# The front of a graph-attention and expert kernel: edges turned on PE, W.a as PE products, loads on two queues

### What is the reference?

```python
x = x + gnn(_layernorm(x), stack([src, dst]), W1, a_src1, a_dst1, b1, W2, a_src2, a_dst2, b2)
x = x + ffn(_layernorm(x)[None], phi, ln_g, ln_b, w1, b1, w2, b2)[0]

def gat_layer(x, W, a_src, a_dst, bias, src, dst, heads, out_c, concat):
    h = (x @ W).reshape(n, heads, out_c)
    al_s = einsum('nhc,hc->nh', h, a_src)
    al_d = einsum('nhc,hc->nh', h, a_dst)
    e = leaky_relu(al_s[src] + al_d[dst], 0.2)
    ex = exp(e - segment_max(e, dst)[dst])
    alpha = ex / (segment_sum(ex, dst)[dst] + 1e-16)
    return segment_sum(h[src] * alpha, dst) + bias
# layer 1: 8 heads x 96, then elu; layer 2: 1 head x 768
```

### Which lines change?

- The edges are loaded in rows of 125 contiguous integers, cast, and transposed by PE; DVE copies the result from PSUM.
- W1 and the first layer's a come on ACT's queue. PE transposes W1 block by block, ACT copies the blocks out, and PE multiplies them with a masked form of a; the products of POOL and reductions of DVE are gone.
- The tile of a source node is found by rounding instead of nine comparisons. The keys are made ahead of the statistics.
- ACT normalises x, with -mean·rstd as bias.
- W2 is loaded a second time, early, into a scratch tile; the second layer's W2·a (POOL products, ACT sums) is made beside the counting loop, and the copy of W2 for the projection is loaded behind the rows of the first head-halves.
- The window is 40 nodes wide, so a counting product has 400 columns. A group is still eight chunks of 125 edges. PE's counting loop itself is as before.

```diff
@@ -25,8 +25,10 @@
 NGROUP = 40
 ECH = EDGES // NGROUP // NP
 PER_PAIR = NGROUP // (NT // 2)
-WIN = 50
-NWIN = NODES // WIN
+WIN = 40
+NWIN = -(-NODES // WIN)
+CHUNKS = NGROUP * ECH
+ROUND = 12582912.0
 SLOPE = 0.2
...
-        AVEC = [at(WK + 3036 + 768 * s, 2, HALF) for s in range(2)]
         BST = at(WK + 4600, NT, 2, 6, parts=NP)
-        SRCI = at(F_OFF, NGROUP, ECH, parts=NP, dtype=I32)
-        DSTI = at(F_OFF + 320, NGROUP, ECH, parts=NP, dtype=I32)
-        SRCF = at(F_OFF + 640, NGROUP * ECH, parts=NP)
+        W1T = at(0, KD, D)
+        RAWI = [at(4608 + 375 * r, 3, NP, dtype=I32) for r in range(2)]
+        RAWF = [at(5358 + 375 * r, 3, NP) for r in range(2)]
+        AV = at(7540, 128, parts=2 * KD)
+        W2S = at(0, KD, D)
+        AW2 = [at(4608 + D * r, D) for r in range(2)]
+        AVEC = [at(WK + 3036 + 768 * r, D) for r in range(2)]
+        ACOL = at(SM + 690, 2 * KD)
+        MASK = at(SM + 714, KD, HEADS)
+        A1 = at(SM + 762, KD, 2 * HEADS)
+        W2C = at(SM + 858, KD, 2)
+        NB = at(SM + 870, NT, parts=NP)
+        SRCF = at(F_OFF + 640, CHUNKS, parts=NP)
         DSTF = at(F_OFF + 960, NGROUP, ECH, parts=NP)
-        TA = at(F_OFF + 1280, NGROUP * ECH, parts=NP)
-        KEYB = at(F_OFF + 1600, NGROUP * ECH, parts=NP)
+        TA = at(F_OFF + 1280, CHUNKS, parts=NP)
+        KEYBH = at(F_OFF + 1600, NGROUP, ECH, parts=NP, dtype=F16)
...
-            for v, a in ((SRCI, src), (DSTI, dst)):
-                sp.dma_start(v, a.rearrange("(g p j) -> p g j", p=NP, j=ECH)).then_inc(edges_in, 16)
-            for v, a in zip(AVEC, (a_dst1, a_src1)):
-                sp.dma_start(v.rearrange("p f c -> p (f c)"), a.rearrange("h c -> (h c)")[None, :].to_broadcast([128, D])).then_inc(avec_in, 16)
-            for k in range(KD):
-                sp.dma_start(W1A[:, k, :, 0:HALF], W1[128 * k:128 * k + 128, :].rearrange("p (f c) -> p f c", f=2)).then_inc(w1_in, 16)
+            for r, a in enumerate((src, dst)):
+                sp.dma_start(RAWI[r][:, 0:2, :], a[0:2 * 128 * NP].rearrange("(a p e) -> p a e", a=2, p=128)).then_inc(edges_in, 16)
+                sp.dma_start(RAWI[r][0:64, 2, :], a[2 * 128 * NP:EDGES].rearrange("(p e) -> p e", p=64)).then_inc(edges_in, 16)
             for a, b in ROWS:
                 sp.dma_start(X[a:b, :, :], x.rearrange("(t p) d -> p t d", p=NP)[a:b, :, :]).then_inc(x_in, 16)
             sp.dma_start(B1C[1:HC + 1, :], b1.rearrange("(h c) -> c h", c=HC), allow_slow_non_contiguous=True).then_inc(b1col_in, 16)
-            sp.wait_ge(h1_psum, NT)
-            for k in range(KD):
-                sp.dma_start(W2A[:, k, :, 0:HALF], W2[128 * k:128 * k + 128, :].rearrange("p (f c) -> p f c", f=2)).then_inc(w2_in, 16)
+            sp.wait_ge(wa_psum, 1)
+            sp.dma_start(W2S, W2.rearrange("(k p) d -> p k d", p=128)).then_inc(w2s_in, 16)
             for v, a in zip(AVEC, (a_src2, a_dst2)):
-                sp.dma_start(v.rearrange("p f c -> p (f c)"), a[0:1, :].to_broadcast([128, D])).then_inc(avec2_in, 16)
+                sp.dma_start(v, a[0:1, :].to_broadcast([128, D])).then_inc(avec2_in, 16)
...
-            sp.wait_ge(wa2_ready, 2 * KD)
             spread_al(1)
             sp.wait_ge(rows_zero, 5)
             spread_rows(0)
             spread_rows(1)
+            sp.wait_ge(h1_psum, NT)
+            for k in range(KD):
+                sp.dma_start(W2A[:, k, :, 0:HALF], W2[128 * k:128 * k + 128, :].rearrange("p (f c) -> p f c", f=2)).then_inc(w2_in, 16)
...
+            c.step(g.memset(MASK, 1.0))
+            c.step(g.affine_select(out=MASK, in_=MASK, compare_op=ALU.is_ge, fill=0.0, base=0, pattern=[[128, KD], [-HC, HEADS]], channel_multiplier=1))
+            g.affine_select(out=MASK, in_=MASK, compare_op=ALU.is_ge, fill=0.0, base=HC - 1, pattern=[[-128, KD], [HC, HEADS]], channel_multiplier=-1).then_inc(mask_ready, 1)
...
-            pool.wait_ge(avec_in, 32)
-            pool.wait_ge(w1_in, 16 * KD)
-            for k in range(KD):
-                for q in range(2):
-                    if k:
-                        pool.wait_ge(wa_ready, 2 * k + q - 1)
-                    g.tensor_tensor(AW[q], W1A[:, k, :, 0:HALF], AVEC[q], ALU.mult).then_inc(aw_ready, 1)
-            pool.wait_ge(wa_ready, 2 * KD)
             g.memset(H1[:, :, :, 0:1], 1.0).then_inc(h1_ones, 1)
-            pool.wait_ge(xhat_ready, NT)
-            pool.wait_ge(w2_in, 16 * KD)
+            pool.wait_ge(w2s_in, 16)
             pool.wait_ge(avec2_in, 32)
             for k in range(KD):
                 for q in range(2):
                     n = 2 * k + q
-                    if n >= len(AW2):
-                        pool.wait_ge(wa2_ready, n - len(AW2) + 1)
-                    g.tensor_tensor(AW2[n % len(AW2)], W2A[:, k, :, 0:HALF], AVEC[q], ALU.mult).then_inc(aw2_ready, 1)
-            pool.wait_ge(wa2_ready, 2 * KD)
+                    if n >= 2:
+                        pool.wait_ge(wa2_ready, n - 1)
+                    g.tensor_tensor(AW2[q], W2S[:, k, :], AVEC[q], ALU.mult).then_inc(aw2_ready, 1)
             pool.wait_ge(neg_ready, 1)
...
+            for r, v in enumerate((a_dst1, a_src1)):
+                act.dma_start(AV[KD * r:KD * r + KD, :], v.rearrange("h c -> (h c)").rearrange("(k p) -> k p", p=128)).then_inc(av_in, 16)
+            for k in range(KD):
+                act.dma_start(W1A[:, k, :, 0:HALF], W1[128 * k:128 * k + 128, :].rearrange("p (f c) -> p f c", f=2)).then_inc(w1_in, 16)
+            def weights_turned(n, w):
+                act.wait_ge(wT_psum, n + 1)
+                a.copy(w[:, n % KD, :], ps[:, 2 * (n % 2):2 * (n % 2) + 2, 0:HALF]).then_inc(wT_ready, 1)
+            for n in range(KD):
+                weights_turned(n, W1T)
+            act.wait_ge(wa_psum, 1)
+            a.copy(W1A[:, :, :, HALF:HALF + HEADS], ps[:, 4, 0:2 * KD * HEADS].rearrange("p (k f h) -> p k f h", f=2, h=HEADS)).then_inc(wa_ready, 1)
             act.wait_ge(var_ready, 1)
             a.activation(STD, STD, ACT.Sqrt).then_inc(std_ready, 1)
-            def x_turned(t, s):
-                act.wait_ge(xT_psum, t * 2 + (s + 1) + 1)
+            act.wait_ge(nb_ready, 1)
+            def normalise(i):
+                a.activation(XH[i % 2], X[:, i, :], ACT.Identity, scale=RSTD[:, i:i + 1], bias=NB[:, i:i + 1]).then_inc(xhat_ready, 1)
+            def x_turned(i):
+                act.wait_ge(xT_psum, i + 2)
                 for f in range(2):
-                    last = a.copy(XT[s][:, 3 * f:3 * f + 3, :], ps[:, f, 0:375].rearrange("p (a b) -> p a b", b=NP))
+                    last = a.copy(XT[i % 2][:, 3 * f:3 * f + 3, :], ps[:, f, 0:375].rearrange("p (a b) -> p a b", b=NP))
                 last.then_inc(xT_ready, 1)
-            def features_out(t, s):
-                act.wait_ge(h1_psum, t * 2 + (s + 1))
+            def features_out(i):
+                act.wait_ge(h1_psum, i + 1)
                 act.wait_ge(h1_ones, 1)
                 for f in range(2):
-                    a.copy(H1[:, bass.ds(t * 2 + s, 1), 4 * f:4 * f + 4, 1:HC + 1].rearrange("p o h c -> p (o h) c"),
-                           ps[0:NP, 4 + 2 * s + f, 0:HALF].rearrange("p (h c) -> p h c", c=HC))
-                a.copy(ALSC[:, bass.ds(t * 2 + s, 1), :].rearrange("p o h -> p (o h)"), ps[0:NP, 5 + 2 * s, HALF:HALF + 8])
-                a.copy(ALDC[:, bass.ds(t * 2 + s, 1), :].rearrange("p o h -> p (o h)"), ps[0:NP, 4 + 2 * s, HALF:HALF + 8]).then_inc(h1_stored, 1)
-            with act.Fori(0, NT // 2) as t:
-                x_turned(t, 0)
-                features_out(t, 0)
-                x_turned(t, 1)
-                features_out(t, 1)
+                    a.copy(H1[:, i, 4 * f:4 * f + 4, 1:HC + 1], ps[0:NP, 4 + 2 * (i % 2) + f, 0:HALF].rearrange("p (h c) -> p h c", c=HC))
+                a.copy(ALSC[:, i, :], ps[0:NP, 5 + 2 * (i % 2), HALF:HALF + 8])
+                a.copy(ALDC[:, i, :], ps[0:NP, 4 + 2 * (i % 2), HALF:HALF + 8]).then_inc(h1_stored, 1)
+            def second_vector(n):
+                act.wait_ge(aw2_ready, n + 1)
+                a.activation(AW2[n % 2], AW2[n % 2], ACT.Identity, accum_out=W2C[:, n // 2, n % 2:n % 2 + 1]).then_inc(wa2_ready, 1)
+            normalise(0)
+            normalise(1)
+            for i in range(NT):
+                x_turned(i)
+                if i + 2 < NT:
+                    normalise(i + 2)
+                features_out(i)
+                if i >= 2:
+                    for n in range(3 * (i - 2) // 2, 3 * (i - 1) // 2):
+                        second_vector(n)
             act.wait_ge(als_psum, 1)
             a.copy(ALDR.rearrange("p (a n) -> p a n", n=NP), PST(0, NT, 4)[0:HEADS]).then_inc(als_stored, 1)
-            def second_vectors(first, last):
-                for n in range(first, last):
-                    act.wait_ge(aw2_ready, n + 1)
-                    w = AW2[n % len(AW2)]
-                    a.activation(w, w, ACT.Identity, accum_out=W2A[:, n // 2, n % 2, HALF:HALF + 1]).then_inc(wa2_ready, 1)
```

(129 more changed lines are left out.)

### What does the profiler show before the change?

How to read it: one execution, slowest core, us unless ns; L and a number is a source line. 1 busy time by engine, 2 the same in 40 slices (tenths; PEclk the granted TensorE clock), 3 DMA queues, 4 the chain that set the end, 5 groups by cost and what they waited for, 6 DMA issues and landing times.

```text
span 2479.1 us, 22864 instructions
## 1 busy us (share of the span) xinstructions
PE 1783.5 (72%) x8951; PEld 779.7 (31%) x8951; DVE 829.5 (33%) x1378; ACT 481.4 (19%) x687; POOL 347.6 (14%) x272
## 2 busy tenths in 40 slices
PE   0799377788999988867677667676676666665766
PEld 0455233345656534312222222222222222121222
DVE  3888899996323311301100110111111111110102
ACT  0011578877241011201000010010010010000000
POOL 4000677776142000000000000000000000000000
PEclk9999688978899999888888888889888888887888
DMA  5000211111140120199999999999999999999997
GB/s 118 1 0 1 78 48 52 53 57 47 48 111 15 68 85 0 47 425 424 424 425 418 425 425 425 425 414 423 425 423 425 425 423 425 425 425 425 425 419 307
DMA packets 133968, 647.98 MB, mean 261 GB/s; under 512 B 19142, under 2 KB 22214, under 8 KB 133873
## 3 DMA queue, kind: packets, MB, share of 16 engines
q1 hardware_dynamic: 133873, 646.65, 64.6%
HBM read 638.80 MB, written 3.98 MB: 259 GB/s over the span
## 4 chain that ended last, share of the span: by engine, by line
DMA 45%; PE 29%; DVE 6%; ACT 4%; issue 3%; SPq 1%; POOL 0%; DVEq 0%; ACTq 0%
DMA arena<-in_L_ffn_w_dram 44%; PE ps L1655 6%; PE ps L1468 5%; PE ps L1623 5%; PE ps L1518 4%; PE ps L1432 2%; PE ps L1381 2%; ACT ps L639 1%; DVE arena L1029 1%; DVE ps L988 1%; SPq L461 1%; PE ps L1546 1%; ACT arena L630 1%; DMA arena<-row_dram 1%; PE ps L1396 1%
## 5 line engine op out<-in xcount | busy, mean ns | idle before, releaser
L1623 PE MATMUL ps<-arena 128*32 128x512 f32 x2304 | 350.7, 755 | 228.4 <-DMA arena<-in_L_ffn_w_dram 226.2
L1655 PE MATMUL ps<-arena 128*32 128x384 f32 x3072 | 356.0, 620 | 190.0 <-DMA arena<-in_L_ffn_w_dram 190.0
L1381 PE MATMUL ps<-arena 125*97 125x313 f32 x640 | 230.1, 506 | 55.3 <-DVE arena L1029 49.3
L1260 DVE SCALAR_TENSOR_TENSOR arena<-ps,arena 125x384 f32<-125x384 f32 x160 | 98.9, 618 | 503.2 <-PE ps L1583 501.0
L1655 PEld LDWEIGHTS ps<-arena 128*32 128x32 f32 x3072 | 108.4, 133 | 421.9 <-DMA arena<-in_L_ffn_w_dram 241.8
L528 POOL TENSOR_TENSOR arena<-arena 125x626 f32<-125x626 f32 x160 | 221.3, 1406 | 45.4 <-ACT arena L630 38.2
L1623 PEld LDWEIGHTS ps<-arena 128*32 128x32 f32 x2304 | 78.2, 129 | 453.9 <-DMA arena<-in_L_ffn_w_dram 256.2
L570 POOL COPY arena<-arena 128x384 f32<-128x384 f32 x14 | 6.7, 506 | 1176.6 <-PE ps L1623 1049.8
L1205 DVE RECIPROCAL arena<-ps 128x1 f32<-128x1 f32 x8 | 1.3, 168 | 501.2 <-PE ps L1546 501.2
L1381 PEld LDWEIGHTS ps<-arena 125*97 125x97 f32 x640 | 113.4, 191 | 156.8 <-DVE arena L1029 65.9
L1029 DVE SCALAR_TENSOR_TENSOR arena<-ps,arena 125x626 f32<-125x626 f32 x160 | 128.3, 804 | 29.5 <-ACT ps L639 29.5
(11 more groups left out here) (205 smaller groups left out, 1534.4 us busy)
## 6 DMA issues: line engine op xcount, KB each, us to landing
arena<-in_L_ffn_w_dram SPq DMA_DIRECT2D x384, 1536.0 KB, 15.8
arena<-in_x_dram SPq DMA_DIRECT2D x2, 3360.0 KB
arena<-al_dram SPq DMA_DIRECT2D x16, 313.0 KB, 3.9
arena<-row_dram SPq DMA_DIRECT2D x16, 312.5 KB, 3.6
arena<-in_L_gnn_W_dram SPq DMA_DIRECT2D x12, 384.0 KB, 6.1
arena<-row_dram SPq DMA_DIRECT2D x16, 273.4 KB, 4.2
out_dram<-arena SPq DMA_DIRECT2D x5, 672.0 KB
arena<-in_L_ffn_phi_dram SPq DMA_DIRECT2D x1, 3072.0 KB, 29.5
```

What stands on the lines that cost most here:

```text
L1381: last = m.matmul(OUTB[:, f, :], H1[:, k, b % HEADS, :], PR[u % 3][:, HS2 * f:HS2 * f + HS2], start=(k == 0), stop=(k == NT - 1))
L1623: last = m.matmul(ps[32 * q:32 * q + 32, j, :], XGS[:, k, q, PSLOT * b:PSLOT * b + 32], RG[slot][:, q, 512 * j:512 * j + 512], start=(u == ...
L1655: last = m.matmul(ps[32 * q:32 * q + 32, 3 + f, 0:HALF], HTS[:, 2 * k + j, q, PSLOT * b:PSLOT * b + 32], RG[slot][:, q, D * j + HALF * f:D ...
```

### What were the times without the change?

| | |
|---|---|
| median of three runs | 2479.41 us (2478.7 to 2481.97) |
| time of the profiled execution | 2480.8 us |
| its span in the profile | 2479.1 us |
| PE, DVE, ACT, POOL busy | 72%, 33%, 19%, 14% |
| granted TensorE clock, mean | 0.879 |

### What did the forecast say?

The serial head up to the counting loop's end was to shrink, the last 1434 us of expert-weight stream (DMA share 1.00) only to move: 2479.4 - 23 (start) - 14 (loop) - 3 (behind) = 2439 us, between 2424 and 2456.

### Faster or slower?

Faster: a run takes 1.3% less time than it did.

| | before | after |
|---|---|---|
| median | 2480.44 us (four runs, 2478.7 to 2481.97) | 2447.26 us (four runs, 2445.65 to 2448.32) |
| span in the profile | 2479.1 us | 2446.4 us |
| granted TensorE clock, mean | 0.879 | 0.873 |

The ratio after to before is 0.9866, with a 95% interval of 0.9854 to 0.9879: 33 us faster.

What follows compares the result with a forecast made beforehand.

Steps and rivals of the forecast that it cites:

- The start of the loop: Serial head: counting loop should start near 54 us instead of 77.8, some 23 us earlier.
- the contiguous rows and the second queue: Head loads: some 6.5 MB at 213 GB/s take about 30 us, so x lands near 33 to 35 us.
- W.a as PE products: Head: W.a becomes PE work running under the load of W1 and x; no separate size given.
- The counting loop: Counting products of 400 columns fall from 80.2 to about 66 us; the loop loses about 14 us.
- PE would end last: Counting loop: both engines nearly full, DVE's one-hots and sums shrink too, so PE ends last; loop loses about 14 us.
- hidden behind PE: Counting loop: POOL's products beside it can slow DVE a little, hidden behind PE; no cost counted.
- The one-hots: Counting loop, DVE: one-hots of 86.8 us lose about 17 us.
- Behind the loop: After the loop: second layer's vector no longer between the rows, but DVE's maxima set the pace; 3 us at most.
- The strongest way to the other side: Counting: a 1000-edge group reaching over 40 nodes or more makes all 32 windows counted, about 7100 us; slower 0.02.

### Why was the prediction right in its total and wrong in the loop?

**Main cause.** The kernel got 33 us faster mainly because its serial head got 22.1 us shorter: the first one-hot starts at 55.7 us instead of 77.8, and everything behind waits for it. Of that, 12.9 us are x arriving earlier, and this comes from the edge load. The 32-byte pieces of the kernel before moved at 26 GB/s, with the DMA engines 0.46 busy (2 to 14 us), and what stood behind them on SyncE's queue waited: the load of dst held the queue for 6.11 us and the broadcast load behind it for 6.21 more (0.59 where the edges come in rows), so that x was issued at 18.4 us. With the edges in rows x is issued at 3.3 us. With only the pieces put back, dst held the queue for 13.55 us and x landed at 41.7 instead of 32.8 us; the kernel took 0.9909 of the kernel before, against 0.9866. With the edges in rows but W1 and the two broadcast loads on SyncE's queue ahead of x, as in the kernel before, it landed at 33.5, so 12.2 us hang on the form of the edge load.

The 22.1 us are read from one execution. In three other kernels with the same work up to the loop (POOL's products left out, the window back at 50 nodes, or both), x was there at 30.8 to 31.3 us and the loop started at 50.9 to 51.5, which is 26 to 27 us earlier than before.

**The start of the loop: predicted 23 us earlier, measured 22.1.** x was forecast for 33 to 35 us and came at 32.8. The forecast argued from bytes over full DMA engines (0.98 busy at 213 GB/s from 20 to 45 us), and gave the contiguous rows and the second queue a part in it together. The bytes and the rows were right. What had held x back lay ahead of that stretch, though, where the engines were not half busy. The second queue had little or no part: with W1 back on SyncE's queue x came at 32.6 us. The Trainium skill, "DMA: Bandwidth & Descriptors", section "Issuing engines are not separate DMA queues", says that issuing from several engines only saves the sequencer's time to issue, and that this is usually small beside the transfer. The first half agrees here (32.6 against 32.8 us). The second half does not hold for a load that stands behind others in pieces: the 160 KB of dst held the queue for 13.55 us and were there at 22.2, while src, just ahead of it and of the same form, held it for 0.36.

**From x to the loop: 9.2 us saved, of 32.1.** The ten tiles of statistics run without W.a's reductions between them, from 45.7 to 64.4 us before and from 32.8 to 47.2 now, 4.3 us less. The keys and most of the window preparation are made before x lands and DVE no longer normalises the first tiles, so from the end of the statistics to the first one-hot it is 8.5 us instead of 13.5, a wait for the square root included. W.a as PE products, forecast to run under the loads, was not quite hidden: the 72 products took 14.5 us at a granted clock of 0.54, nearly all of them at the 1.2 GHz level, after 7.2 us of transposes at 1.00 and a long idle time before those. ACT takes the square root behind its copy of W.a, with a table load of 1.28 us between them, and DVE waited 4.3 us for it. In the three other kernels with this head the products took 12.2 to 12.5 us and the wait was 1.0 to 2.1 us. With W1 ahead of x on one queue it was 0.3 us and the loop started at 52.7; the whole kernel was no faster by it (0.9869 of the kernel before, against 0.9866).

**The counting loop: predicted 14 us shorter, measured 3.5.** The forecast let PE's counting products lose 14 us with their columns, and the loop with them, as PE would end last. This is the step that failed, twice.
- The first error was to call the slowing of DVE by POOL's products (those for the second layer's attention vector, moved beside the loop) "hidden behind PE". They cost 10.4 us: with them left out the loop took 162.3 us instead of 172.7, and the kernel 0.9832 of the kernel before instead of 0.9866; at a window of 50 nodes they cost 9.8. Beside POOL eight one-hots take 3.23 us instead of 1.96. The Trainium skill, "GPSIMD Engine Reference", section "Specifications", says that the engine shares its SBUF interfaces with VectorE and contends with it in two-port modes and with two SBUF inputs. The trace agrees in that both of DVE's half-precision operations stretch beside POOL; it shows the durations, not the interface. PE had slack on paper (153.8 us busy in 172.7), but it and DVE hand over one-hot by one-hot through a ring of eight, so a late one-hot is a late product: PE waited 3.57 us in that place.
- The second was the size of the window's gain. The one-hots were scaled by their columns, to lose 17 us; they lost 8.4 (86.6 to 78.2 us, both without the products), because eight of 500 columns take 2.17 us and eight of 400 take 1.95: about half of the 271 ns of one does not depend on columns (an estimate from these two sizes). PE's counting products lost 11.4 us without POOL's products, near the 14 that were taken for them. Together the window is worth 9.3 us of loop (171.6 to 162.3), or 8.7 with the products in.
- Added up: 176.2 before, less 4.6 (loop at window 50 without products: 171.6), less 9.3 for the window, plus 10.4 for POOL gives the 172.7 measured. The 4.6 were not in the sum. That they are DVE's normalisation, handed to ACT, fits the 5.1 us that its eight tiles inside the loop took before, but it was not tried alone.

**Behind the loop: at most 3 us predicted, 2.9 measured.** Before, POOL's products ran in this stretch, beside DVE's maxima. Three small DVE operations of five columns took 0.49, 1.46 and 1.73 us there, and take 0.17, 0.17 and 0.16 now; the same three took 0.17, 0.17 and 0.16 already in the next pass of the kernel before, with POOL idle. So POOL slows DVE here too: the change moved this cost from here, where it was 3 us, into the loop, where it is 10.

**The attention stage: no term in the sum, measured 3.8 us shorter.** This is not shown to be the change's. The code there is nearly the same, and in the six kernels tried beside the two it took 322.5 to 329.7 us. In the kernel before the clock fell to 0.50 from 588 to 601 us, and DVE waited 5.7 us in that time for a transpose of PE; in the changed kernel the clock was 1.00 at the same step of the work. Where such a dip falls was not controlled by any run.

The total, 2447 against 2439 predicted, came out near partly by luck: the loop brought 10.5 us less than forecast, while 3.8 us that no step had forecast came in the attention stage. The strongest way to the other side, a group of edges that reaches over the window, did not happen.

### What carries over to other kernels?

Look at how long a load holds the queue that issues it, and at the rate at which it moves, not only at its bytes: loads in many small pieces delay the *issue* of what stands behind them on their queue, even where the DMA engines are half idle, and turning such data on an idle engine afterwards can cost less. A load on another queue was not held up here. Before work is moved "beside" a busy loop onto POOL, price it at the contention it already shows in the old trace next to DVE, and count it on the engine that hands over one item at a time, even if another engine looks fuller. Scale an operation by its columns only on the share that two sizes of it show to depend on columns.

### What did the hardware show that was not expected?

- The same dst load in 32-byte pieces (5000 of them) held SyncE's queue for 6.11 us in the kernel before and for 13.55 us in the kernel with the pieces put back and W1 on ACT's queue; in rows of 500 bytes its two loads took 0.62 and 0.66 us of issue. The load of src, in as many pieces but first on the queue, held it for 0.37 and 0.36 us.
- In pieces of 32 bytes the edges moved at 25 to 26 GB/s with the DMA engines 0.45 busy; with the edges in rows 282 GB/s were moved from 4 to 20 us, at a share of 1.05.
- Two broadcast loads (0.8 MB) ahead of W1 and x moved x by only 0.9 us, less than x moved between kernels with the same head (30.8 to 32.8 us).
- ACT loaded a table for 1.28 us between its copy of W.a and the square root; in the kernel before no load stood ahead of the square root but the one at 0.87 us.
- PE's clock was granted at 1.00 before the 72 small W.a products and at 0.54 during them in the changed kernel; they took 12.2 to 15.5 us in kernels in which they are the same.
